# Extra matmuls in front of and inside a 112-step scan of a decoder layer

### What is the reference?

```python
def _newton_schulz(G):
    X = G.T / (jnp.linalg.norm(G) + 1e-07)
    A = X @ X.T
    X = a * X + (b * A + c * (A @ A)) @ X
    return X.T

def step(carry, inp):
    S, m = carry
    xi, ki, qi, di = inp
    eps = di / (1.0 + di * jnp.sum(ki * ki, axis=-1, keepdims=True))
    err = jnp.einsum('bdn,bn->bd', S, ki) - xi
    grad = (eps * err)[..., None] * ki[:, None, :]
    m = BETA * m + grad
    S = S - ALPHA * jax.vmap(_newton_schulz)(m)
    y = jnp.einsum('bdn,bn->bd', S, qi)
    return ((S, m), y)
```

### Which lines change?

A helper `keep_busy` issues one 128x128 fp32 matmul whose result nothing reads. It is called 36 times in front of the scan, right before TensorE waits for the first pair, and writes to `up_bank`. In each step it is called twice and writes to `y1_bank`: once behind the error matmuls and ahead of `mk_rows`, once behind the wait for `ebn_ready` and ahead of the `y1` matmuls. It writes columns 256 to 383 of the bank, which no other matmul of the scan uses. Nothing is removed.

```diff
+WARM = 36
...
+            def keep_busy(to):
+
+                mm(to[:, 2 * P:3 * P], block_ones[:, :], ident[:, :], start=True, stop=True)
+
...
             mm(y1_bank[:, :], flat_p, zeros, start=True, stop=True)
+            for _ in range(WARM):
+                keep_busy(up_bank)
             pe.wait_ge(pair_ready, 1)
...
                     last.then_inc(err_ready, 1)
+                    keep_busy(y1_bank)
                     mk_rows(next_rows(1 - par, 2 * B), m_old)
...
                     pe.wait_ge(ebn_ready, t + 1)
+                    keep_busy(y1_bank)
                     pe.wait_ge(kbd_ready, t + 1)
```

### Where does the old version spend its time?

How to read it: one execution, slowest core, us unless ns; L and a number is a source line. 1 busy time by engine, 2 the same in 40 slices (tenths; PEclk the granted TensorE clock), 3 DMA queues, 4 the chain that set the end, 5 groups by cost and what they waited for, 6 DMA issues and landing times.

```text
span 1379.2 us, 28289 instructions
## 1 busy us (share of the span) xinstructions
PE 1256.7 (91%) x8992; PEld 918.3 (67%) x8992; DVE 691.7 (50%) x2187; ACT 512.8 (37%) x1500; POOL 457.3 (33%) x1655
## 2 busy tenths in 40 slices
PE   4869999989999999999998999998999999889993
PEld 2337777767777777777776777776566666655552
DVE  6484554544555554545544455454455665552224
ACT  1253443444444434444434344340344444521221
POOL 0004444444444444445444444440111111211112
PEclk9885555555555555555555555558999999989997
DMA  4013000000000000000000000001300100230112
GB/s 113 1 57 107 0 0 0 0 1 0 0 0 0 0 0 0 0 0 0 0 0 1 0 0 0 0 0 41 160 18 18 33 17 0 97 146 29 35 42 69
DMA packets 15917, 34.02 MB, mean 25 GB/s; under 512 B 6945, under 2 KB 10913, under 8 KB 14689
## 3 DMA queue, kind: packets, MB, share of 16 engines
q1 hardware_dynamic: 13760, 28.04, 6.1%
q0 software_dynamic: 2112, 5.51, 1.3%
HBM read 29.87 MB, written 5.51 MB: 26 GB/s over the span
## 4 chain that ended last, share of the span: by engine, by line
PE 81%; issue 6%; DVE 6%; ACT 5%; DMA 2%; POOL 1%; DVEq 0%; POOLq 0%; SPq 0%; ACTq 0%
PE bank L513 18%; PE spread_banks L610 6%; PE bank L550 5%; PE bank L502 4%; PE bank L538 4%; PE bank L581 4%; PE bank L508 4%; PE bank L571 3%; ACT cols L1303 3%; PE bank L594 3%; PE bank L490 2%; PE bank L495 2%; PE spread_banks L781 2%; PE bank L562 2%; PE bank L569 2%
## 5 line engine op out<-in xcount | busy, mean ns | idle before, releaser
L513 PE MATMUL bank<-m_b,p_bd 128*128 128x128 f32 x456 | 136.6, 456 | 1.1 <-POOL p_bd L1502 1.1
L513 PE MATMUL bank<-outer,p_bd 128*128 128x128 f32 x448 | 135.8, 459 | 0.0
L1294 ACT COPY s_b<-bank 128x512 f32<-128x512 f32 x113 | 66.2, 586 | 163.8 <-PE bank L513 163.8
L1502 POOL TENSOR_TENSOR p_bd<-q_now,mask_b 128x128 f32<-128x128 f32 x112 | 45.6, 407 | 244.9 <-ACT q_now L1320 244.9
L513 PEld LDWEIGHTS bank<-outer,p_bd 128*128 128x128 f32 x448 | 106.5, 328 | 21.5 <-issue 21.5
L610 PE MATMUL spread_banks<-tables,arena 128*112 128x375 f32 x256 | 104.6, 492 | 9.3 <-ACT arena L1355 7.1
L513 PEld LDWEIGHTS bank<-m_b,p_bd 128*128 128x128 f32 x456 | 110.8, 333 | 1.3 <-POOL p_bd L1502 1.3
L1067 DVE TENSOR_REDUCE arena<-spread_banks 112x1 f32<-112x375 f32 x128 | 70.0, 547 | 79.3 <-PE spread_banks L610 78.5
L1320 ACT ACTIVATE q_now<-q_one,cols 128x16 f32<-128x16 f32 x112 | 34.4, 307 | 193.0 <-DVE q_one L1007 193.0
L1519 POOL TENSOR_TENSOR arena<-tables,small 128x448 f32<-128x448 f32 x32 | 29.8, 934 | 218.8 <-PE spread_banks L610 177.2
L545 PEld LDWEIGHTS spread_banks<-g_row,block_ones 32*128 32x128 f32 x896 | 57.6, 305 | 64.9 <-DVE g_row L970 64.9
(11 more groups left out here) (269 smaller groups left out, 2750.7 us busy)
## 6 DMA issues: line engine op xcount, KB each, us to landing
tables<-in_w_r SPq DMA_DIRECT2D x8, 1536.0 KB, 12.0
arena<-in_ctx_t SPq DMA_DIRECT2D x8, 375.0 KB, 3.0
rows_dram<-in_c_zero SPq DMA_DIRECT2D x1, 1792.0 KB, 8.4
arena<-rows_dram POOLq DMA_DIRECT2D x14, 128.0 KB, 2.4
out_dram<-w_out POOLq DMA_DIRECT2D x14, 128.0 KB, 2.0
arena<-in_w_shared SPq DMA_DIRECT2D x1, 1536.0 KB, 6.6
mask_i<-in_mask SPq DMA_DIRECT2D x8, 187.5 KB, 3.7
arena<-in_xt SPq DMA_DIRECT2D x1, 896.0 KB, 4.8
```

Of the source, the lines that this page charges most:

```text
L513: last = mm(st_bank[:, c * P:(c + 1) * P], flat_p, m_old[:, c, :], start=False, stop=False, skip_group_check=True)
L1294: nc.scalar.copy(s_b[:, :, :].rearrange("p c n -> p (c n)"), bank[7][:, :]).then_inc(sb_ready, 1)
```

### What were the times without the change?

| What | Value |
|---|---|
| median of 3 runs | 1382.71 us |
| profiled execution | 1380.78 us, its span 1379.2 us |
| PE busy | 1256.7 us (91%), 8992 matmul instructions |
| DVE, ACT, POOL busy | 691.7, 512.8, 457.3 us |
| mean granted TensorE clock | 0.674 of full speed |
| chain that ended last | PE 81%, issue 6%, DVE 6%, ACT 5%, DMA 2% |

### What happened to the run time?

The changed kernel took 1497.35 us, median of four runs from 1483.15 to 1509.59 us, against 1382.01 us for the kernel before: a ratio of 1.08, 95% interval 1.0704 to 1.0897. The profiled execution is the longest of the four, 1509.59 us with a span of 1507.9 us and a mean granted clock of 0.668; the other three, from which the ratio comes, had 0.671 to 0.684.

The account below looks back on a forecast made before the run. The prediction took the scan to be bound by TensorE at half clock; at full clock a step would take 5.25 us, and 112 steps x 2.15 would save about 241 us, hence 1140 us, range 1105 to 1430 us.

Parts of the forecast that it names:

- The strongest way to slower: In the scan: clock lost at its start or ScalarE's loop turn, not rising; 0.6 us a step, 1450 us; slower 0.35.
- The 36 matmuls: In front of the scan: about 8 us at full clock in idle time of about that length; scan begins at 2.4 GHz.
- A step at full clock: In the scan: TensorE streaming halves, small operations of other engines keep their length; 5.25 us a step.
- the sum: Per step: some 4 of 7.4 us streaming halves, less 0.43 us for two dummies; 2.15 us saved over 112 steps.
- The turn of ScalarE's loop: In the scan: idle 3.15 us, three times, could lose the clock; lost only at the first turn, about 1373 us.

### Why was the prediction wrong?

The forecast was 1140 us, from 1105 to 1430, on the reading that full clock, once kept over the idle stretch in front of the scan, would last. The kernel took 1497.35 us, 8% more than before.

**The main cause.** The clock was not held, and the added matmuls were then paid at half clock. In the profiled execution it fell after some four of the 112 steps, at 124.6 us. From there a step took 8.60 us in place of 7.345, 1.25 us more; over 107.6 steps, less the gain of the first four, that is 127 us of the 128.7 us by which the profiled spans differ. With only one of the two added matmuls left in each step, a step at half clock cost 0.39 us more (the second) or 0.855 us more (the first), which add up to those 1.25 us.
**What the place of a matmul does.** With one wide matmul (128 columns of weights) a step between the error matmuls and `mk_rows`, the kernel took 1465.69 us and lost full clock at 120 us; with the same matmul moved behind the spreading of the gradient row, 1337.87 us, and the clock lasted 28 steps. Two things differ. At half clock the first place costs 0.855 us a step, the other 0.215 us. And the idle time lies elsewhere. In the first place the matmul fills the wait in front of the spreading of the gradient row, but `mk_rows` comes later and the norm, which needs its result, too: at full clock the norm's matmul starts 2.22 us behind the error matmuls in place of 1.75 to 2.12, and TensorE idles 0.47 to 0.63 us in front of it. In the other place it does not idle there from the second step on, but up to 0.62 us in front of the spreading. So neither the busy time nor the longest idle time of a step tells the kernel that lost full clock from the one that kept it. The moved matmul also writes another PSUM bank; what that does by itself was not tried.

**The mis-sized term.** The strongest way to slower was seen: the clock lost, and two matmuls paid at half clock; but at 0.6 us a step and 1450 us, which the stated range, up to 1430 us, left out. It measured 1.25 us. The second matmul was put down as partly hidden and cost 0.39 us of its own 0.42. The first cost 0.855 us, twice its length: its weights are 128 columns wide, and from the start of the error matmuls to the start of `mk_rows` 1.28 us passed in place of 0.40. With weights of 16 columns in the same place it ran beside its neighbours and cost 0.42 us.

**What held.** The 36 matmuls did bring the scan to its start at full clock, and they delayed it by only some 0.7 us (from 98.17 to 98.85 us). A step at full clock was put at 5.25 us; it took 5.58 with both matmuls, 5.175 with the one in the wait for the norm. That closeness is in part luck, for the sum does not come out as written: 4 us of a 7.4 us step halved, less 0.43 us for the added matmuls, saves 1.57 us a step and not 2.15, which would make 5.83 us and 1207 us in all; and no row shows that 4 us of a step are streaming. The turn of ScalarE's loop was named as the place where the clock could go: with the matmul in that wait it went there, at 3.08 us of idle time, and stayed away; with seven it went there too and came back 23 to 68 us after each fall.

The Trainium skill, page "TensorE: Matmul & The Clock Gate", section "HAM oscillation — how this bites in real kernels", puts the loss of full clock down to idle gaps between bursts of matmuls. The traces agree in front of the scan, where the kernel before idled 7.29 us and lost full clock, and at the loop's turns (2.88 and 3.08 us of idle time); inside the steps they go beyond this section, since the changed kernel lost full clock there with no idle time over 0.63 us.

What stays open: which property of the stream of matmuls decides it. The runs show that the place of a matmul matters, not by what rule. What the number does is not separated from the place: the five matmuls more that kept full clock lay in two waits, and the two of the change held it for a shorter time (to 124.6 us) than the second of them alone (to about 133 us). Each moment at which full clock was lost is read from one execution, and the mean clocks of the changed kernel's runs, 0.668 to 0.684, show that it is not the same in all. A loop of ScalarE without the idle turn was not tried.

### What carries over to other kernels?

Here a matmul that only keeps the clock paid off in a wait, behind the work that ends the wait, and cost most ahead of work that another engine needs. Try several places, and count what such matmuls cost at half clock first, because that is the price if the clock goes. Before full clock is booked as a gain, look for the longest idle stretch of the loop (here 3.15 us where another engine's loop turns), and test the holding by itself. Filling the idle time in front of a loop brought nothing by itself here: the loop's first step lost the clock again.

### What was not expected of the hardware?

- A full-width matmul between groups of matmuls with 16 columns of weights cost 0.855 us a step at half clock, twice its own 0.42 us; a 16-column one in the same place cost 0.42 us.
- Full clock can come back in the scan at half clock: with seven matmuls a step it did 68, 68 and 23 us after it fell at a turn, though TensorE was shown busy 20.00 of 20 us in the stretch behind the first fall; with one wide matmul in the wait for the norm, shown busy 167.55 of 170 us, it did not during the 84 steps left.
- Idle time of 0.62 us in a step did not cost full clock during 28 steps with the matmul in the wait for the norm; with both matmuls of the change and none over 0.63 us it was lost after four.
- With one thin matmul a step, ten runs of the same kernel spread from 1358.62 to 1417.81 us, with the mean clock between 0.732 and 0.68; with the moved one four runs lay within 0.9 us.
